# Per-batch weight products in four column strips, the weights staged in a two-slot ring

## The edit

The 16 products of a group go to the four 32-partition strips of a single PSUM bank (`tile_position=(0, b * S)`), in an order that takes the four strips in turn; two banks alternate between groups. One ScalarE copy of 128x512 replaces the four copies of 32x512. The products no longer read `c0w` at offsets from registers: the 16 weight matrices of a group are put beforehand into `cw[g % 2]`, a ring of two slots in memory of `act` that is not used at this time, and TensorE reads fixed addresses there. VectorE copies 10 of the 16 from `c0w`; SyncE issues DMA transfers from DRAM for the other 6 (64 KB each), and both read offsets into registers. The order of SyncE's queue changes: the loads of expert weights are spread between the ring's loads, and the shared expert's weights and the zeros come behind them.

```diff
@@ -70,6 +70,7 @@
     GB = G * P // S
     GP = G * P
     QB = P // S
+    NCOPY = 10
 
     NBLK = NT + E0 - 1
     NBLKP = -(-NBLK // 4) * 4
@@ -165,6 +166,8 @@
         b2r = [sb(f"b2r{k}", [P, H]) for k in range(2)]
         blk_x = [sb(f"blk_x{s}", [P, ROW]) for s in range(4)]
 
+        cw = [a[:, :, :].rearrange("p c t -> p (c t)").rearrange("p (b h) -> p b h", h=H) for a in act]
+        assert C1 * GP == GB * H and H == P
         act0, act1 = (a[:, C0:C1, :].rearrange("p c t -> p (c t)") for a in act)
         assert 4 * H + 2 * F0 <= (C1 - C0) * GP
         blk_y = [act0[:, s * H:(s + 1) * H] for s in range(4)]
...
@@ -364,23 +368,45 @@
 
         @block.sync
         def _(sp):
-            sp.dma_start(acc[:, 0:G, :], x_g[0]).then_inc(x_ld[0], 16)
+            c0_rows = c0_w.rearrange("s c h -> (s c) h")
+
+            def load_x(g):
+                sp.dma_start(acc[:, g * G:(g + 1) * G, :], x_g[g]).then_inc(x_ld[g], 16)
+
+            def load_cond(g):
+                if g >= 2:
+                    sp.wait_ge(pe_c, g - 1)
+                _, offs = nc.values_load_multi_w_load_instructions(
+                    w0off[0:1, g * GB + NCOPY:(g + 1) * GB], engines=(mybir.EngineType.SP,), min_val=0,
+                    max_val=(NSUB - 1) * P, skip_runtime_bounds_check_because="subjects are under NSUB")
+                for b in range(NCOPY, GB):
+                    sp.dma_start(cw[g % 2][:, b, :], c0_rows[ds(offs[b - NCOPY], P), :]).then_inc(cw_ld[g % 2], 16)
+
+            def load_gate_up(r):
+                sp.dma_start(w_raw[:, r * 2 * F0x2:(r + 1) * 2 * F0x2].rearrange("p (e f) -> p e f", e=2),
+                             f0_gate_up[2 * r:2 * r + 2].rearrange("e p f -> p e f")).then_inc(g_ld[r], 16)
+
             sp.dma_start(w0off[:, :], subj).then_inc(ld_small, 16)
-            sp.dma_start(acc[:, G:2 * G, :], x_g[1]).then_inc(x_ld[1], 16)
+            load_x(0)
+            load_x(1)
+            sp.wait_ge(off_ready, 1)
+            load_cond(0)
             sp.dma_start(subjI[:, :], subj.partition_broadcast(NSUB)).then_inc(ld_tab, 16)
             sp.dma_start(langI[:, :], lang.partition_broadcast(NLANG)).then_inc(ld_tab, 16)
             for dst, src in ((c0bs[:, :], c0_b), (gam[:, :], c1_gamma), (bet[:, :], c1_beta),
                              (rt0[:, :], f0_router), (rt1[:, :], f1_router)):
                 sp.dma_start(dst, src).then_inc(ld_tab, 16)
+            load_cond(1)
             for g in range(2, NG):
-                sp.dma_start(acc[:, g * G:(g + 1) * G, :], x_g[g]).then_inc(x_ld[g], 16)
+                load_x(g)
+            load_gate_up(0)
+            for g in range(2, NG):
+                load_cond(g)
+                load_gate_up(g - 1)
+            load_gate_up(E0 // 2 - 1)
             sp.dma_start(shg[:, :], f0_sh_gate).then_inc(ld_sh0, 16)
             sp.dma_start(shu[:, :], f0_sh_up).then_inc(ld_sh0, 16)
             sp.dma_start(shd[:, :, :], f0_sh_down.rearrange("(c p) h -> p c h", p=P)).then_inc(ld_sh0, 16)
-
-            for r in range(E0 // 2):
-                sp.dma_start(w_raw[:, r * 2 * F0x2:(r + 1) * 2 * F0x2].rearrange("p (e f) -> p e f", e=2),
-                             f0_gate_up[2 * r:2 * r + 2].rearrange("e p f -> p e f")).then_inc(g_ld[r], 16)
 
             sp.wait_ge(poolk, 3)
             zw = ROW * 4
@@ -608,10 +634,8 @@
                 if n < NG:
                     if n + 1 < NG:
                         copy_x(n + 1)
-                    for b in range(2):
-                        eng.wait_ge(pe_c, QB * n + b + 1)
-                        cp(condS[b * S:(b + 1) * S, :, :],
-                           PS[1 + b][0:S, :].rearrange("p (i h) -> p i h", h=H)).then_inc(condA, 1)
+                    eng.wait_ge(pe_c, n + 1)
+                    cp(t3[:, :], PS[1 + n % 2][:, :]).then_inc(condA, 1)
                 if n >= 1:
                     eng.wait_ge(pe_tok, n)
                     cp(disp[:, (n - 1) * G:n * G, 0:H],
@@ -772,11 +796,25 @@
                 return ap.to_broadcast(shape)
 
 
+            def copy_cond(g):
+                if g >= 2:
+                    dve.wait_ge(pe_c, g - 1)
+                _, offs = nc.values_load_multi_w_load_instructions(
+                    w0off[0:1, g * GB:g * GB + NCOPY], engines=(mybir.EngineType.DVE,), min_val=0,
+                    max_val=(NSUB - 1) * H, skip_runtime_bounds_check_because="subjects are under NSUB")
+                for b in range(NCOPY):
+                    ins = v.tensor_copy(cw[g % 2][:, b, :], c0w[:, ds(offs[b], H)])
+                ins.then_inc(cw_cp, 1)
+
+            dve.wait_ge(ld_small, 16)
+            v.tensor_scalar(w0off[:, :], w0off[:, :], float(H), None, ALU.mult).then_inc(off_ready, 1)
             v.memset(a_w1[:, HID:NCH * P], 0.0)
             link(v.memset(w_at[:, :, :], 0))
             v.memset(a_b1[TAIL:LASTK, NCH - 1:NCH], 1.0).then_inc(dve_ready, 1)
-            dve.wait_ge(ld_small, 16)
-            v.tensor_scalar(w0off[:, :], w0off[:, :], float(H), None, ALU.mult).then_inc(off_ready, 1)
+            dve.wait_ge(off_ready, 1)
+            dve.wait_ge(ld_c0w, 16)
+            copy_cond(0)
+            copy_cond(1)
             dve.wait_ge(poolk, 19)
             link(v.tensor_copy(rowF[:, :], rowI[:, :]))
             link(v.tensor_scalar(other[:, :], colL[:, :], rowF[0:NLANG, :], -BIG, ALU.not_equal, ALU.mult))
@@ -812,10 +850,8 @@
                                     bc(c0bT[:, m * GB:n * GB].unsqueeze(2), [P, GB, S]),
                                     ALU.add).then_inc(hT_done, 1)
                 if n < NG:
-                    for b in range(2, 4):
-                        dve.wait_ge(pe_c, QB * n + b + 1)
-                        v.tensor_copy(condS[b * S:(b + 1) * S, :, :],
-                                      PS[1 + b][0:S, :].rearrange("p (i h) -> p i h", h=H)).then_inc(condD, 1)
+                    if 1 <= n < NG - 1:
+                        copy_cond(n + 1)
                 if n == 0:
                     dve.wait_ge(pe_tab, 1)
                     link(v.tensor_copy(c0bT[:, :], PS[6][:, 0:B]))
@@ -1166,8 +1202,7 @@
                 if n + 1 < NG:
                     x_in(n + 1)
                 if n >= 1:
-                    pe.wait_ge(condA, 2 * n)
-                    pe.wait_ge(condD, 2 * n)
+                    pe.wait_ge(condA, n)
                     if n == 1:
                         pe.wait_ge(tab_done, 1)
                     else:
@@ -1177,19 +1212,17 @@
                     last.then_inc(pe_ht, 1)
                 if n < NG:
                     pe.wait_ge(xT_done, n + 1)
-                    if n == 0:
-                        pe.wait_ge(ld_c0w, 16)
-                        pe.wait_ge(off_ready, 1)
-                    _, offs = nc.values_load_multi_w_load_instructions(
-                        w0off[0:1, n * GB:(n + 1) * GB], engines=(mybir.EngineType.PE,), min_val=0,
-                        max_val=(NSUB - 1) * H, skip_runtime_bounds_check_because="subjects are under NSUB")
-                    for b in range(QB):
-                        for i in range(G):
+                    pe.wait_ge(cw_ld[n % 2], 16 * (GB - NCOPY) * (n // 2 + 1))
+                    pe.wait_ge(cw_cp, n + 1)
+                    if n >= 2:
+                        pe.wait_ge(condA, n - 1)
+                    for i in range(G):
+                        for b in range(QB):
                             t = i * QB + b
-                            last = mm(PS[1 + b][0:S, i * H:(i + 1) * H],
-                                      xT[n % 2][:, t * S:(t + 1) * S], c0w[:, ds(offs[t], H)],
-                                      start=True, stop=True)
-                        last.then_inc(pe_c, 1)
+                            last = mm(PS[1 + n % 2][b * S:(b + 1) * S, i * H:(i + 1) * H],
+                                      xT[n % 2][:, t * S:(t + 1) * S], cw[n % 2][:, t, :],
+                                      start=True, stop=True, tile_position=(0, b * S))
+                    last.then_inc(pe_c, 1)
                 if n == 0:
                     pe.wait_ge(dve_ready, 2)
                     pe.wait_ge(ld_tab, 16 * 7)
```

More of the change, by code:

```diff
@@ L255, in adaln_moe_two_layers @@
         off_ready = sem("off_ready")
+        cw_ld = [sem(f"cw_ld{k}") for k in range(2)]
+        cw_cp = sem("cw_cp")
         pe_tab = sem("pe_tab")
@@ L261, in adaln_moe_two_layers @@
         condA = sem("condA")
-        condD = sem("condD")
         pe_ht = sem("pe_ht")
```

## What the kernel has to compute

```python
def _L0_cond_ref(x, subjects, weights, b):      # x (128, 32, 128), subjects in 0..15, weights (16, 128, 128)
    w = weights[subjects]
    out = jnp.einsum('bnc,bcd->bnd', x, w)
    out = out + b[subjects][:, None, :]
    return out
...
x = x + _L0_ffn_ref(_L0_cond_ref(x, itok_B_0_15, L0_cond_weights, L0_cond_b), ...)   # top-1 of 16 experts + shared
x = x + _L1_ffn_ref(_L1_cond_ref(x, itok_B_0_8, ...), ...)                           # top-2 of 8 experts + shared
```

## Baseline

| | before |
|---|---|
| time, median of 3 (lowest to highest) | 534.61 us (532.8 to 536.77) |
| profiled execution: its own time / its span | 529.83 us / 528.1 us |
| busy in the span: PE, DVE, ACT, POOL | 447.9, 240.6, 247.3, 256.9 us |
| mean granted TensorE clock | 0.942 |
| L1189, PE, 256 instructions | 31.0 us busy |
| L817, DVE, 16 copies 32x512 out of PSUM | 10.9 us busy, mean 682 ns |
| L613, ACT (told at L596), 16 copies 32x512 out of PSUM | 9.3 us busy, mean 584 ns |
| first L1189 starts, last L1189 ends | 9.27 us, 62.40 us |
| first L1219 on the chain (shared expert) | 66.65 us |
| first scatter L536 on the chain | 84.25 us |
| DMA engines, mean busy share, 8 to 64 us | 1.03 to 1.13 |

### Its profile

The page is one execution under the profiler, slowest core; times in us unless marked ns, Lnnn a source line. Parts: engine busy times, 40 slices in busy tenths (PEclk is TensorE's granted clock), DMA queues, the critical chain, the costliest instruction groups (busy, mean ns, idle before and its releaser), DMA issues.

```text
span 528.1 us, 9983 instructions
## 1 busy us (share of the span) xinstructions
PE 447.9 (85%) x3128; PEld 385.9 (73%) x3130; DVE 240.6 (46%) x708; ACT 247.3 (47%) x593; POOL 256.9 (49%) x272
## 2 busy tenths in 40 slices
PE   6798889946999998899998979928999999999900
PEld 4697745635777785478786869928999999999800
DVE  1344495422555554244777856312333233323237
ACT  2244486103555552446546434403555555555424
POOL 3013567770655555500236777760665555655510
PEclk8999999996999999999999689978999999999955
DMA  9999921112222220800001111113244424321169
GB/s 256 395 322 375 379 58 55 50 50 50 75 71 68 77 65 7 241 5 2 16 29 43 46 51 45 51 42 99 66 119 122 115 64 138 110 79 34 35 186 299
DMA packets 66130, 57.96 MB, mean 110 GB/s; under 512 B 9484, under 2 KB 53151, under 8 KB 66098
## 3 DMA queue, kind: packets, MB, share of 16 engines
q1 hardware_dynamic: 58402, 43.99, 28.0%
q0 software_dynamic: 7168, 12.51, 7.3%
q10 hardware_dynamic: 528, 1.05, 0.5%
HBM read 30.28 MB, written 29.47 MB: 113 GB/s over the span
## 4 chain that ended last, share of the span: by engine, by line
PE 63%; issue 10%; POOL 10%; DVE 8%; DMA 5%; ACT 2%; POOLq 1%; SPq 0%; DVEq 0%; ACTq 0%
PE PS L1459 14%; PE PS L1145 8%; PE PS L1189 6%; POOL rows L568 5%; PE PS L1381 4%; POOL rows L536 4%; PE PS L1268 4%; PE PS L1447 4%; PE PS L1448 4%; PE PS L1449 4%; PE PS L1253 2%; PE PS L1255 2%; PE PS L1254 2%; PE PS L1368 2%; PE PS L1206 2%
## 5 line engine op out<-in xcount | busy, mean ns | idle before, releaser
L586 POOL DMA_INDIRECT back<-grp_y,grp_i x80 | 79.7, 996 | 71.3 <-DVE grp_y L1102 57.4
L568 POOL DMA_INDIRECT rows<-disp,slot x64 | 64.8, 1013 | 65.4 <-DVE slot L946 46.4
L1459 PE MATMUL PS<-w2r,act 128*128 128x128 f32 x640 | 77.7, 275 | 0.0
L1459 PEld LDWEIGHTS PS<-w2r,act 128*128 128x128 f32 x640 | 74.7, 192 | 0.0
L735 ACT ACTIVATE act<-PS,b1r 128x256 f32<-128x256 f32 x160 | 62.7, 475 | 14.5 <-PE PS L1449 14.5
L547 POOL DMA_INDIRECT back<-act,blk_i x48 | 47.0, 980 | 43.0 <-DVE act L906 22.8
L1102 DVE TENSOR_TENSOR grp_y<-PS,b2r 128x256 f32<-128x256 f32 x40 | 17.0, 425 | 89.3 <-PE PS L1459 89.3
L596 ACT ACTIVATE xh<-PS 128x256 fp32r<-128x256 f32 (+1 forms) x48 | 20.0, 418 | 72.1 <-PE PS L1145 72.1
L1447 PE MATMUL PS<-xh,w1h 128*128 128x256 f32 x160 | 48.3, 302 | 0.0
L1448 PE MATMUL PS<-xl,w1h 128*128 128x256 f32 x160 | 45.0, 281 | 0.0
L1449 PE MATMUL PS<-xh,w1l 128*128 128x256 f32 x160 | 45.0, 281 | 0.0
(11 more groups left out here) (215 smaller groups left out, 946.5 us busy)
## 6 DMA issues: line engine op xcount, KB each, us to landing
rows<-zrow SPq DMA_DIRECT2D x32, 258.0 KB, 4.6
grp_x<-rows SPq DMA_DIRECT2D x40, 129.0 KB, 2.3
w_raw<-in_f_gate_up SPq DMA_DIRECT2D x8, 512.0 KB, 8.2
back<-zrow SPq DMA_DIRECT2D x8, 512.0 KB, 6.1
back<-back SPq DMA_DIRECT2D x16, 256.0 KB, 4.5
blk_x<-rows SPq DMA_DIRECT2D x48, 64.5 KB
acc<-in_x SPq DMA_DIRECT2D x8, 256.0 KB, 5.0
y0g<-back SPq DMA_DIRECT2D x8, 256.0 KB, 3.3
```

Of the source, the lines that this page charges most:

```text
L568: gp.indirect_dma_start(rows1, bass.IndirectOffsetOnAxis(ap=slot[:, k, t:t + 1], axis=0), disp[:, t, :], None, bounds_check=E1 * CAP - 1, ...
L586: gp.indirect_dma_start(back1, bass.IndirectOffsetOnAxis(ap=grp_i[v % NX][:, u:u + 1], axis=0), grp_y[k][:, u, :], None, bounds_check=last ...
L1459: last = mm(PS[5 + k][:, u * P:(u + 1) * P], act[k][:, c, u * P:(u + 1) * P], w2r[e][:, c, :], start=c == 0, stop=c == C1 - 1)
```

## Forecast, written ahead of the run

TensorE's order of work sets the pace before, VectorE's after, at about 5.3 us a group. Five periods give 6.5 us, the last group 3 us, less 0.5 us: 9 us, from 534.6 to 525.5 us, range 516 to 534.

## On the chip

New time over old: 0.995, so faster.

The changed kernel takes 530.45 us (median of 42 runs, 526.94 to 535.17), the kernel before 533.56 us (42 runs, 529.5 to 539.32). The ratio is 0.995, with a 95% interval of 0.9931 to 0.9969: a gain of about 3 us, where 9 us were forecast.

A forecast was written before the change was run, and what follows sets the result against it.

The forecast's parts named there:

- within the 1%: Whole kernel: time changes by less than 1% either way, chance 0.25; faster by over 1% had 0.63, slower 0.12.
- forecast of 9.5 us up to the first shared product: Before the shared expert: 6.5 us from five shorter group periods plus 3 us from the last group.
- Products of 3.68 us a group become about 1.5 us in four strips: TensorE's products per group: strips overlap imperfectly, 3.68 to about 1.5 us; TensorE alone then needs some 4 us a group.
- The pace falls from 6.6 to 5.3 us a group, set by VectorE: Middle groups: VectorE's 2.1 us remaining, ring copies up to 3 us and register reads 0.3 us make about 5.3 us.
- the 0.30 us taken as a bound: VectorE's ten 128x128 ring copies: each at most the 0.30 us of one out of PSUM, 3 us a group.
- SyncE was put at some 3 us a group: SyncE's queue: six issues of 0.33 us plus register work, some 3 us; transfers hold only if they land late.
- The first groups win nothing and lose nothing: First groups: no gain, since the ring must fill, VectorE's 20 copies precede the tables, and x loads follow ring transfers.
- Five periods of 5.3 us: From the third group on: five periods fall from 6.6 to 5.3 us, 6.5 us gained in all.
- The last group gives another 3 us, by shorter products and an earlier copy: Last group before the shared expert: shorter products and an earlier copy save another 3 us.
- gaps of 0.6 us: TensorE's 6.6 us group period before the change: some 0.6 us of it counted as gaps.
- Afterwards the gain is passed on, less 0.5 us for the postponed zeros: Shared expert and GpSimd's scatter: they follow and pass the gain on; 0.5 us deducted in case postponed zeros crowd them.
- The way to a slower kernel, transfers that land late: Ring transfers: six land late behind 512 KB of expert weights, groups take 7.5 us, about 540 us in total.

## Review

### Why the prediction was wrong

The direction was right and the range held the time, but the gain was a third of the forecast: 3.1 us instead of 9, which is within the 1% that the prediction gave a chance of 0.25. The main cause: the forecast had no term for TensorE's clock. Behind the faster products TensorE waited more, its granted clock over the first 66 us fell from 0.97 to 0.73, and the serial work behind the last group ran at 0.50. With products of zeros put into TensorE's waits, and nothing else changed, the clock stood at 1.00 from 48 to 64 us, the last group's products started at 56.5 us as in the changed kernel (56.1), the first shared product came at 63.3 instead of 65.9 us, the first scatter at 74.3 instead of 76.8, and the whole kernel took 527.0 us (four runs, 526.2 to 528.3), ratio 0.9866 (0.981 to 0.9921) to the kernel before, where the change alone has 0.995. So by the medians 3.4 of the missing 5.9 us came back when the clock was held up.

Point by point, from the forecast of 9.5 us up to the first shared product:

- *Products of 3.68 us a group become about 1.5 us in four strips, and TensorE alone would need some 4 us a group.* Right, and too cautious, at full clock: 1.08 us, a factor of 3.4. The Trainium skill, "TensorEngine Tiling (Array Packing)", section Theoretical Speedup, gives up to 4 for an operand of at most 32; the traces agree with something below it. At half clock TensorE alone needs more than 4 us: in the kernel with GpSimd's subtractions put behind VectorE's copies, TensorE was busy without a pause from 40 to 48 us at a granted clock of 0.50 and took 6.3 us a group. With the ring and the new queue order kept but the products put back into one strip after the other, the kernel took 534.2 us, the same as before (ratio 1.0011, 0.9976 to 1.0046), so the strips, with the single copy that they allow, carry the gain.
- *The pace falls from 6.6 to 5.3 us a group, set by VectorE.* The number was right by luck: four periods from 26.82 to 48.09 us are 5.3 us each, but VectorE did not set them. Its copies cost 0.145 us each, half the 0.30 us taken as a bound; reading ten offsets cost it 1.07 us, where the prediction had 0.3 us, an estimate that no row and no run supports; and in every second group it waited 2.1 to 2.4 us for TensorE. SyncE was put at some 3 us a group. The trace shows a read of 1.27 us, six issues in 2.9 us and a load of expert weights of 0.43 us in one stream nearly without a pause, 4.9 us a set, and 5.7 and 6.3 us in two sets with a longer issue. TensorE waited 1.6, 0.3 and 2.3 us ahead of the fourth, fifth and sixth group's products, and they start about when SyncE's last transfer lands (issued at 29.94 us, 2.0 us to landing, products at 32.18 us). With all 16 copies given to VectorE and no transfers, the third group's products started 3.2 us earlier, but the pace was 5.7 us, so the next limit lay close behind.
- *The first groups win nothing and lose nothing.* They lost 1.2 us against the profile that the prediction read, 0.6 us against the mean of three. The third group's x is issued at 15.6 us behind two ring loads, TensorE is idle from 15.4 to 18.6 us and then works at half clock, but neither decides it. Loading that x earlier brought the second group's products from 20.5 to 17.7 us, and the third group's only from 26.8 to 26.6 us. With products of zeros in the waits the clock was 1.00 from 12 to 27 us, and the third group's started at 27.1 us. What fits all three is SyncE's third set of ring transfers, issued from 21.1 to 24.9 us; with no ring transfers the third group's products started at 23.6 us.
- *Five periods of 5.3 us.* The fifth took 8.0 us, a loss of 2.7 us: ten ring copies took 6.45 us instead of 1.45 beside six subtractions of GpSimd. That step had no term in the sum. The Trainium skill, "SBUF — State Buffer", section Who interferes with whom, says that a VectorE copy in a two-port mode and a GpSimd instruction block each other, the later one for the whole of the earlier, that an operation with two SBUF inputs contends with a GpSimd instruction that reads SBUF, and that a reduction never does; the traces agree: copies of up to 1305 ns next to subtractions of 1.27 us, first-maximum operations of 1.02 and 1.25 instead of 0.29 us, reductions still 0.29 us. With the subtractions put behind the copies the last products came 1.6 us earlier and the first shared product not at all, because the next VectorE operations collided instead, and TensorE was still at half clock; that profile is of an execution 3.9 us above the median of its kernel.
- *The last group gives another 3 us, by shorter products and an earlier copy.* This is the step that failed by most. From the last group's products to the first shared product it took 7.8 us before, 4.8 us by the forecast, and 9.8 us in fact, 5.0 us more. Of these, 2.9 us came back when the waits were filled (6.9 us): at half clock the router's products took 1.89 instead of 1.06 us twice, transposes and the products themselves likewise. The rest is VectorE's chain, which the products of 3.68 us used to hide: first maximum and bias add, 56.0 to 58.8 us, are now waited for. At full clock too the router's products start at 59.2 us, 1.6 us behind the end of the last group's products.
- *Sum.* 9.5 forecast, less 1.2, 2.7 and 5.0, is 0.6 us, which is what the two first profiles show (66.5 and 65.9 us). The remainder of the measured gain most likely lies in the baseline: that profile of the kernel before was of an execution 3.7 us under the median. Two more had the first shared product at 70.7 and 67.9 us, with TensorE's reads of 16 offsets at a median of 2.2 instead of 1.7 us. The change takes this read off TensorE's queue; the prediction saw it only as "gaps of 0.6 us". How much of the gain this is was not tested.
- *Afterwards the gain is passed on, less 0.5 us for the postponed zeros.* It is passed on: over eleven profiles of nine kernels the first shared product ranges from 59.5 to 70.7 us, and the rest of the span stays between 461.3 and 466.4 us; it is longest where the first shared product is earliest. The zeros cost nothing seen: the last scatter lands after 2.31 us, before after 2.29, at the same 0.98 us each.
- *The way to a slower kernel, transfers that land late.* It did not come: 2.0 us from issue to landing in the median, 3.3 us at most, while the DMA share fell from 1.04 to 0.59 over 40 to 48 us.

On the clock the rows show two levels: 0.50 (1.2 GHz) behind a wait of 3.2 us for x and one of 5.0 us for VectorE, and 1.00 (2.4 GHz) over 12 to 27 and 56 to 64 us once the waits held products of zeros. The Trainium skill, "TensorE: Matmul & The Clock Gate", section What's actually happening, says that half rate is the default state and activity releases it. The traces agree as far as these stretches go, but a TensorE that the profile calls busy is not always given the full clock: with the subtractions later it was busy 8.00 of 8 us at 0.50. Reckoned at the lower level, the last two sets of router products alone would have put 1.7 us into this sum (1.89 instead of 1.06 us each).

Two things stay open: whether moving GpSimd's subtractions is worth anything on top of the changed kernel (ratio 0.990, 0.9866 to 0.9933, but no earlier scatter in the trace of its slowest execution), and what the start would be with both x and clock in order, which wasn't tried.

### What to carry to other kernels

When a change makes TensorE's work a third as long, what TensorE still has to do around it may run at half clock: reckon the serial tail at both clocks, and look at the granted clock of the stretch in the first profile after. Reckon the queue of an issuing engine whole, reads of offsets and other loads included: it was 4.9 us a group here and not 3. Work taken off the busiest engine also uncovers the chain it hid; name the next engine's operations one by one, and look at what GpSimd does beside each VectorE copy. Take the baseline of a stage from several profiles before small differences are read from one.

### What the runs showed of the hardware that was not expected

- Reading offsets from SBUF into registers is slow and, on TensorE, uneven: 16 values on TensorE's sequencer took 1.1 to 3.6 us (medians 1.7, 2.2 and 2.2 us in three profiles), 10 on VectorE's 1.07 us, 6 on SyncE's 1.27 us.
- A 128x128 float32 copy from SBUF to SBUF by VectorE, addressed by a register, follows the one before it every 0.145 us (ten in 1.45 us), against 0.29 us for one out of PSUM; beside GpSimd's subtractions one took up to 1305 ns. Three small operations of 128x16 went from 0.17 to 0.19 us each to 1.17 to 1.21 us.
- 32 product instructions of 32 columns take 1.08 us in four strips against 3.68 us in one, and adding 19 products of zeros (128x512 each) made the kernel 3.4 us faster, 527.0 against 530.45 us.
- TensorE busy 8.00 of 8 us, with products, router products and transposes, was granted 0.50 all the while (40 to 48 us, subtractions later).
